# Means of the output weights on ScalarE instead of VectorE, two loads in other places, and new orders on every engine

**Profiler page.** One profiled execution on the slowest core, in us unless ns is written; L12 is line 12 of the kernel. 1 busy time (PEld: TensorE's weight loads), 2 busy tenths in 40 slices (PEclk: granted clock), 3 DMA queues, 4 the chain that ended last, 5 costly groups with the idle time before them and its releaser, 6 DMA issues.

```text
span 180.2 us, 3552 instructions
## 1 busy us (share of the span) xinstructions
PE 171.1 (95%) x1208; PEld 125.7 (70%) x1208; DVE 132.2 (73%) x302; ACT 117.2 (65%) x239; POOL 103.3 (57%) x157
## 2 busy tenths in 40 slices
PE   7989999979999999899999999999999999999990
PEld 7557686748735687588688687576867688888870
DVE  3498999996997586777138783176898996767971
ACT  3029719975557738596999564389736777789650
POOL 6042299975947419899987982075333884275000
PEclk9999999999999999999999999999999999999999
DMA  5999993000349964069990255711315568000347
GB/s 157 314 396 366 386 357 131 2 0 4 98 146 332 266 137 116 19 207 299 306 222 16 118 163 221 190 45 62 94 41 188 169 254 272 8 2 2 116 177 292
DMA packets 18050, 30.14 MB, mean 167 GB/s; under 512 B 3056, under 2 KB 8176, under 8 KB 17776
## 3 DMA queue, kind: packets, MB, share of 16 engines
q1 hardware_dynamic: 18032, 29.92, 52.0%
HBM read 19.95 MB, written 9.96 MB: 166 GB/s over the span
## 4 chain that ended last, share of the span: by engine, by line
PE 17%; DMA 14%; DVE 6%; ACT 5%; POOL 4%; SPq 4%; issue 3%; DVEq 0%; ACTq 0%
PE ps L486 15%; DMA x_scratch<-x_turned 4%; DMA hs<-hs_scratch 3%; POOL hst_lo L1576 3%; DMA hs_scratch<-hs_turned 3%; ACT stage L828 2%; DMA wk<-rz_scratch 2%; DVE xs L1239 2%; PE ps L504 2%; DMA x_turned<-x_scratch 2%; SPq L394 2%; SPq L373 2%; DVE hs_turned L1170 1%; ACT ps L889 1%; SPq L384 1%
## 5 line engine op out<-in xcount | busy, mean ns | idle before, releaser
L1570 POOL TENSOR_TENSOR attt_lo<-wk,attt_hi 128x512 fp32r<-128x512 f32 x16 | 21.4, 1356 | 12.1 <-ACT attt_hi L846 12.0
L486 PE MATMUL ps<-wo_hi,attt_hi 128*128 128x512 f32 x64 | 25.8, 403 | 0.3 <-POOL attt_lo L1570 0.3
L486 PE MATMUL ps<-wo_hi,attt_lo 128*128 128x512 f32 x64 | 25.3, 395 | 0.0
L486 PE MATMUL ps<-wo_lo,attt_hi 128*128 128x512 f32 x64 | 25.2, 394 | 0.0
L1566 POOL TENSOR_TENSOR xs<-xs,beta_bc 128x512 f32<-128x512 f32 x16 | 20.6, 1322 | 7.9 <-DMA beta_bc<-beta 6.8
L1212 DVE TENSOR_SCALAR stage<-stage,exp_max 128x1024 f32<-128x1024 f32 x16 | 12.8, 817 | 8.5 <-ACT stage L828 8.5
L809 ACT ACTIVATE hs<-xs,ln_bias,ln_rstd 128x512 f32<-128x512 f32 x16 | 12.1, 807 | 10.7 <-POOL ln_bias L1558 10.7
L815 ACT ACTIVATE q_sb<-ps,bq_sb 128x512 f32<-128x512 f32 x16 | 10.9, 683 | 12.2 <-PE ps L486 8.1
L828 ACT ACTIVATE stage<-ps 128x1024 f32<-128x1024 f32 x16 | 15.9, 1023 | 3.3 <-PE ps L586 3.3
L486 PE MATMUL ps<-hst_hi,wq_hi 128*128 128x512 f32 x44 | 17.8, 403 | 0.2 <-ACT q_sb L815 0.2
L486 PE MATMUL ps<-hst_hi,wq_lo 128*128 128x512 f32 x44 | 17.4, 395 | 0.0
(11 more groups left out here) (127 smaller groups left out, 403.0 us busy)
## 6 DMA issues: line engine op xcount, KB each, us to landing
wk<-rz_scratch SPq DMA_DIRECT2D x32, 128.0 KB, 2.8
out<-xs SPq DMA_DIRECT2D x16, 256.0 KB, 2.6
xs<-x SPq DMA_DIRECT2D x3, 1024.0 KB, 9.0
x_scratch<-x_turned SPq DMA_DIRECT2D x6, 512.0 KB, 3.1
x_turned<-x_scratch SPq DMA_DIRECT2D x24, 128.0 KB, 3.0
hs_scratch<-hs_turned SPq DMA_DIRECT2D x2, 1024.0 KB, 5.6
hs<-hs_scratch SPq DMA_DIRECT2D x8, 256.0 KB, 5.4
wk<-wk_t SPq DMA_DIRECT2D x4, 256.0 KB, 6.8
```

Of the source, the lines that this page charges most:

```text
L486: last = pe.matmul(dst, w, m, start=start and i == 0, stop=stop and i == n - 1, skip_group_check=unseen)
L1570: pool.tensor_tensor(attt_lo[:, :, c, :], att[:, c, :].rearrange("p (t n) -> p t n", t=NT), attt_hi[:, :, c, :].bitcast(F32), ALU.subtract ...
```

**Old kernel.**

| | before |
|---|---|
| median of 2 runs | 181.92 us (181.67 to 182.18) |
| profiled execution | 181.88 us |
| its span | 180.2 us |
| TensorE (PE) busy | 171.1 us, 95% |
| VectorE (DVE) busy | 132.2 us, 73% |
| ScalarE (ACT) busy | 117.2 us, 65% |
| GpSimd (POOL) busy | 103.3 us, 57% |
| granted TensorE clock | 0.999 of full speed |

**Reference program.**

```python
def _xattn(hs, at, mask, ...):                      # hs = layernorm(x), at = ctx
    q, k, v = proj(hs, Wq, bq), proj(at, Wk, bk), proj(at, Wv, bv)      # 16 heads of 32
    scores = clip(einsum('bhsd,bhtd->bhst', q, k) / sqrt(32), -50, 50)
    probs = softmax(clip(where(attend, scores, -10000.0), -50, 50))
    ctx = einsum('bhst,bhtd->bhsd', probs, v)       # heads put side by side: 512 columns
    delta = rs * (ctx @ Wo.T + bo)                  # rs = clip(residual_scale, 0, 0.3)
    mu = delta.mean(axis=-1, keepdims=True)
    var = jnp.mean((delta - mu) ** 2, axis=-1, keepdims=True)
    return (delta - mu) / jnp.sqrt(var + 1e-5) * ln_gamma + ln_beta

def _ffn(x, router_w, down_w, up_w):                # 8 experts of 16, the best 2 count
    gate = softmax(x @ router_w.T) * top2_mask
    a = silu(einsum('bth,eih->beti', x, down_w))
    return einsum('beth,bte->bth', einsum('beti,ehi->beth', a, up_w), gate)

# x (4, 512, 512), ctx (4, 64, 512), float32
x = x + _xattn(layernorm(x), ctx, mask, ...)
x = x + _ffn(layernorm(x), router_w, down_w, up_w)
```

**Modification.** ScalarE forms minus the mean of each row of `wo` (four chunks) and of `bo`, by a pass with a scale of -1/512 that accumulates along the row; its full result goes to a buffer that is overwritten later. VectorE no longer takes statistics of them (`bn_stats`, `bn_aggr`), and only adds the mean to `wo`. ScalarE also centres `bo`. The load of the second context chunk goes ahead of that of the first `wv` chunk, and the second `wk` chunk ahead of the second half of x. The lists of steps are permuted on all engines, over the whole kernel, and the table of PSUM banks is another one. No other computation is added or removed. The diff, cut to its core (the permutations after the first 60 us are left out, most of them exchanges of neighbours):

```diff
@@ semaphores and buffers @@
-        w_st = sb("w_st", [P, KC + 1, 6])
-        w_mv = sb("w_mv", [P, KC + 1, 2])
+        w_mean = sb("w_mean", [P, KC + 1])
@@ sync: loads, sends and stores @@
             ctx_load(0)
             wk_load(0)
+            ctx_load(1)
             wv_load(0)
-            ctx_load(1)
             x0_load(0)
             wv_load(1)
             ctx_load(2)
+            wk_load(1)
             x0_load(1)
-            wk_load(1)
...
@@ tensor: order of the first stages @@
             values(0)
             values(1)
             keys(1)
+            keys(2)
             hs_transpose(0, 0)
             hs_transpose(0, 1)
-            keys(2)
+            values(2)
+            keys(3)
             hs_transpose(0, 2)
             hs_transpose(0, 3)
-            values(2)
-            keys(3)
             values(3)
...
             query(0, 1)
             query(0, 2)
-            scores(0, 0)
             hs_transpose(1, 0)
+            query(0, 3)
             hs_transpose(1, 1)
-            query(0, 3)
             hs_transpose(1, 2)
             hs_transpose(1, 3)
+            scores(0, 0)
             expert_means()
+            query(1, 0)
             scores(0, 1)
-            query(1, 0)
             sums(0, 0)
+            weigh(0, 0)
+            query(1, 1)
             sums(0, 1)
-            query(1, 1)
+            scores(1, 0)
             query(1, 2)
-            weigh(0, 0)
-            scores(1, 0)
             weigh(0, 1)
             query(1, 3)
+            sums(1, 0)
             weigh(1, 0)
-            sums(1, 0)
             scores(1, 1)
             project(0, 0)
             project(0, 1)
             project(0, 2)
             project(0, 3)
+            sums(1, 1)
             weigh(1, 1)
-            sums(1, 1)
...
@@ scalar: new functions @@
+            def wo_mean(c):
+
+                if c == 0:
+                    act.wait_ge(wo_in, 16)
+                act.activation(wo_hi[:, c, :], wo_raw[:, c, :], ACT.Identity, scale=-1.0 / H,
+                               accum_out=w_mean[:, c:c + 1]).then_inc(wo_mean_ok, 1)
...
+            def bo_mean():
+                act.wait_ge(bo_in, 16)
+                act.activation(x1_turned[:, 0, 0:H], bo_bc[:, :], ACT.Identity, scale=-1.0 / H,
+                               accum_out=w_mean[:, KC:KC + 1]).then_inc(bo_mid_ok, 1)
+
+            def bo_centre():
+                act.wait_ge(bo_mid_ok, 1)
+                act.activation(bo_bc[:, :], bo_bc[:, :], ACT.Identity, bias=w_mean[:, KC:KC + 1]
+                               ).then_inc(bo_mid_ok, 1)
@@ scalar: order of the first stages @@
             query_out(0, 0)
+            wo_mean(0)
+            wo_mean(1)
             wo_high(0)
-            up_high()
+            query_out(0, 1)
             wo_high(1)
             hs_norm(1, 0)
-            query_out(0, 1)
-            wo_high(2)
             hs_norm(1, 1)
+            query_out(0, 2)
             hs_norm(1, 2)
-            query_out(0, 2)
             hs_norm(1, 3)
             hs_hi(1, 0)
+            up_high()
+            query_out(0, 3)
             hs_hi(1, 1)
+            hs_hi(1, 2)
+            hs_hi(1, 3)
+            wo_mean(2)
             exp_scores(0, 0)
             exp_scores(0, 1)
-            query_out(0, 3)
-            hs_hi(1, 2)
-            hs_hi(1, 3)
+            wo_high(2)
+            wo_mean(3)
+            bo_mean()
+            query_out(1, 0)
             exp_scores(0, 2)
             exp_scores(0, 3)
-            query_out(1, 0)
...
             wo_high(3)
+            bo_centre()
...
@@ vector: centring of the output weights @@
             def centre_wo(c):
-
-                if c == 0:
-                    dve.wait_ge(wo_in, 16)
-                dve.bn_stats(w_st[:, c, :], wo_raw[:, c, :]).then_inc(w_st_ok, 1)
-                hold(w_st_ok, c + 1)
-                dve.bn_aggr(w_mv[:, c, :], w_st[:, c, :]).then_inc(w_mv_ok, 1)
-                dve.wait_ge(w_mv_ok, c + 1)
-                dve.tensor_scalar(wo_raw[:, c, :], wo_raw[:, c, :], w_mv[:, c, 0:1], None, ALU.subtract
+                dve.wait_ge(wo_mean_ok, c + 1)
+                dve.tensor_scalar(wo_raw[:, c, :], wo_raw[:, c, :], w_mean[:, c:c + 1], None, ALU.add
                                   ).then_inc(wo_mid_ok, 1)
...
-            def centre_bo():
-                dve.wait_ge(bo_in, 16)
-                dve.bn_stats(w_st[:, KC, :], bo_bc[:, :]).then_inc(bo_mid_ok, 1)
-                dve.wait_ge(bo_mid_ok, 1)
-                dve.bn_aggr(w_mv[:, KC, :], w_st[:, KC, :]).then_inc(bo_mid_ok, 1)
-                dve.wait_ge(bo_mid_ok, 2)
-                dve.tensor_scalar(bo_bc[:, :], bo_bc[:, :], w_mv[:, KC, 0:1], None, ALU.subtract
-                                  ).then_inc(bo_mid_ok, 1)
-
@@ vector: order of the first stages @@
             clean_marks(1)
             clean_limited(1)
+            clean_finite(1)
             tile_stats(0, 0)
-            clean_finite(1)
...
             centre_wo(0)
             centre_wo(1)
-            centre_wo(2)
             value_blocks(0)
             value_blocks(1)
             tile_stats(2, 0)
             tile_stats(2, 1)
             hs_lo(1, 0)
+            tile_stats(2, 2)
             hs_lo(1, 1)
-            clip(0, 0)
-            tile_stats(2, 2)
             hs_lo(1, 2)
             hs_lo(1, 3)
+            centre_wo(2)
+            clip(0, 0)
...
```

More of the change, by code:

```diff
@@ L277, in build @@
         n_sq_ok, n_ve_ok, n_rstd_ok = sem("n_sq_ok"), sem("n_ve_ok"), sem("n_rstd_ok")
-        w_st_ok, w_mv_ok, wo_mid_ok, bo_mid_ok = sem("w_st_ok"), sem("w_mv_ok"), sem("wo_mid_ok"), sem("bo_mid_ok")
+        wo_mean_ok, wo_mid_ok, bo_mid_ok = sem("wo_mean_ok"), sem("wo_mid_ok"), sem("bo_mid_ok")
         tanh_ok, lmax_ok, lsub_ok, lexp_ok = sem("tanh_ok"), sem("lmax_ok"), sem("lsub_ok"), sem("lexp_ok")
@@ L437, in _ @@
             spread_in(1, 0)
+            spread_out(1, 1)
             x1_send(0, 0)
-            spread_out(1, 1)
             spread_in(1, 1)
@@ L461, in _ @@
             store(0, 1)
+            x1_send(2, 1)
             store(0, 2)
-            x1_send(2, 1)
             store(0, 3)
@@ L740, in _ @@
             project(2, 1)
+            sums(3, 1)
             weigh(3, 0)
-            sums(3, 1)
             project(2, 2)
@@ L746, in _ @@
             up(0, 1)
+            up(0, 2)
+            hid_transpose(1, 0)
             weigh(3, 1)
-            hid_transpose(1, 0)
-            up(0, 2)
             up(0, 3)
@@ L759, in _ @@
             project(3, 2)
-            project(3, 3)
             hid_transpose(1, 1)
             hid_transpose(2, 0)
+            project(3, 3)
+            up(1, 2)
             down(2, 2)
@@ L769, in _ @@
             down(3, 1)
-            up(1, 2)
             up(1, 3)
@@ L886, in seed @@
                 if (b, t) == (0, 0):
-                    act.wait_ge(bo_mid_ok, 3)
+                    act.wait_ge(bo_mid_ok, 2)
                 act.wait_ge(freeing[before[0]], banks.count(before))
@@ L977, in _ @@
             wo_high(3)
+            bo_centre()
+            exp_scores(1, 0)
+            att_hi(0, 0)
+            exp_scores(1, 1)
             query_out(1, 2)
-            att_hi(0, 0)
-            exp_scores(1, 0)
-            exp_scores(1, 1)
             att_hi(0, 1)
             att_hi(0, 2)
+            query_out(1, 3)
             att_hi(0, 3)
-            query_out(1, 3)
             seed(0, 0)
             exp_scores(1, 2)
-            exp_scores(1, 3)
             seed(0, 1)
             seed(0, 2)
+            exp_scores(1, 3)
+            projected_squares(0, 0)
             seed(0, 3)
-            projected_squares(0, 0)
             hs_hi(2, 0)
+            hs_hi(2, 1)
             projected_squares(0, 1)
-            hs_hi(2, 1)
             hs_hi(2, 2)
@@ L1001, in _ @@
             projected_squares(0, 3)
-            x1_squares(0, 1)
             hs_norm(3, 0)
             hs_norm(3, 1)
+            x1_squares(0, 1)
+            att_hi(1, 1)
             hs_norm(3, 2)
-            x1_squares(0, 2)
             query_out(2, 0)
             hs_norm(3, 3)
-            att_hi(1, 1)
+            x1_squares(0, 2)
+            query_out(2, 1)
             x1_squares(0, 3)
-            query_out(2, 1)
+            query_out(2, 2)
             att_hi(1, 2)
-            query_out(2, 2)
             x1_out(0, 0)
+            att_hi(1, 3)
             x1_out(0, 1)
-            att_hi(1, 3)
             query_out(2, 3)
@@ L1021, in _ @@
             seed(1, 2)
+            x1_out(0, 2)
             exp_scores(2, 1)
             seed(1, 3)
-            x1_out(0, 2)
+            x1_out(0, 3)
             projected_squares(1, 0)
-            x1_out(0, 3)
             down_scaled(0, 0)
@@ L1031, in _ @@
             projected_squares(1, 1)
+            hs_hi(3, 0)
             x1_squares(1, 0)
-            hs_hi(3, 0)
             hs_hi(3, 1)
             hs_hi(3, 2)
+            hs_hi(3, 3)
```

(109 more changed lines are left out.)

**Predicted.** The prediction took TensorE, busy for 171.1 of 180.2 us, to bound the kernel. From 181.9 us it took off 1.5 us of shortened waits and added 0.5 us of new ones: 180.9 us, range 179.5 to 182.5.

**After the run.** Slower: a run takes 1.6% more time than it did.

| | before | changed |
|---|---|---|
| median | 181.60 us (180.77 to 183.54, 10 runs) | 185.56 us (182.76 to 187.37, 11 runs) |
| ratio | | 1.0159, interval 1.0106 to 1.0213 |
| profiled execution, its span | 181.88 us, 180.2 us | 185.42 us, 183.7 us |
| TensorE busy, weight loads busy | 171.1 us, 70% | 172.4 us, 69% |
| mean granted clock | 0.999 | 0.986 |

The changed kernel is slower by 1.6%. The ratio compares undisturbed executions alone, so it is smaller than that of the medians.

What follows compares the result with a forecast made beforehand.

Steps and rivals of the forecast that it cites:

- the stage that was costed: The window from 30 to 40 us, where VectorE is busy for 9.6 us of 10 and ScalarE for 8.5.
- Step one: Two TensorE waits, ahead of batch 1's first query and the second values step, shrink: 1.1 + 0.4 = 1.5 us gained.
- the 0.7 us one: TensorE's wait ahead of the second values step, for the cleaned context; about half of it was to stay.
- Step two: TensorE, busy 171.1 of 180.2 us, bounds the whole kernel, so the 1.5 us gained shortens the total time.
- Step three: New small waits, 0.5 us: scores of batch 0 come later, their exponentials stand behind the mean passes on ScalarE.
- The way to the slower side: ScalarE's 5.8 us delay batch 0; TensorE waits some 2 us ahead of weigh steps and first projection; 183 us.

**Why the prediction was wrong.**

**The main cause of the measured 1.6%** is a stretch of ScalarE's order, far behind the stage that was costed. There the copy of a fetched x1 tile (x1 is the input with the attention added, turned by a round trip through DRAM) was moved ahead of an exponential and a seed (the copy of the bias into a PSUM bank), and the copy of the next tile ahead of the squares of projection (1, 0). With these two moves alone put back the kernel took 182.11 us, 1.0002 times the kernel before (0.9969 to 1.0035), against 1.0159 (1.0106 to 1.0213) with them. In the trace with them ScalarE stood idle for 2.58 us until the transfer landed, with 1.6 us of ready work behind it. The squares, scalings and gates that followed came 1.4 to 3.7 us later, and TensorE waited for 1.0 us ahead of a transpose and for 2.2 us ahead of the scores whose bank the late scaling frees. The two moves weren't tried one by one; in the trace the second delays the squares by 0.5 us.

A part of the two waits is not ScalarE's delay itself, but where it pushed VectorE. The gate multiplication ahead of the transpose ran into GpSimd's row of subtractions and took 1.44 us in place of 0.42; ending after 0.42 us, at 98.58 us, it would have been ready before TensorE, whose last projection step ended at 98.65. The residual ahead of the late scaling took 1.76 us in place of 0.90. By this estimate some 1.9 of the 3.2 us of waits are VectorE operations made longer.

**The clock took its share.** In the profiled execution of the changed kernel TensorE was busy for 2.1 us of the 4 between 98 and 102 us, and the granted clock then fell: 0.70 on the mean between 102 and 106 us and 0.87 between 106 and 110, a mixture of full clock and of time at the lower of its two levels, 1.2 GHz in place of 2.4. The row of the scores behind the wait shows it: 16 matmuls took 1.74 us in place of 1.11.

```profile
103.27 1.74 PE L585 MATMUL ps<-q_sb,k_sb 32*64 32x512 f32 x16 [2.17 <-DVE cen L1253]
```

From `query(3, 0)` to the next sums it went 6.73 us in place of 5.75. The two make 1.6 us, and with the 3.2 us of waits 4.8 of the 5.3 us that were lost from 85 to 112 us; the rest isn't accounted for. With ScalarE's moves and one exchange of VectorE put back, TensorE waited 1.8 us in one piece in this stretch and the granted clock stayed at 1.00. The Trainium skill, in "Perfetto Trace Analysis", section Matmul Optimizations, says that the matmul engine scales its power with its utilization, so matmuls should run back to back; the trace of the changed kernel agrees, with 2.1 us of work in 4 us and the 0.70 behind it.

**Step one, a gain of 1.5 us in the first 60 us from two waits: right for these waits, and in part luck for the sum.** The 1.2 us wait ahead of the first query of batch 1 is gone and the 0.7 us one is 0.4 us, as forecast, and the first projection starts 1.6 us earlier. But new waits of 0.2 to 0.3 us came up on the way, so that TensorE's idle time ahead of the first projection fell only from 3.7 to 2.7 us. The other 0.6 us come from the busy time of the same steps, 56.9 us before and 56.3 in the new order; the forecast had no term for it, and the traces don't say why. ScalarE's passes for the means took 0.64 us and 0.21 us for the accumulator, 0.85 us each, where 1.0 us had been forecast.

**Step two, that this gain reaches the end: wrong.** It accounts for a gain that didn't come, and not for the loss: with ScalarE's moves put back the kernel took 182.11 us, 1.2 us above the forecast of 180.9. The forecast took TensorE for the engine that sets the time, since it is busy for 171.1 of 180.2 us and the list of its waits is short. But a list of waits tells only who is late, not who is just in time. In the kernel before, the low parts of batch 3 end on GpSimd at 102.62 us and the query that needs them starts at 102.76 us, without a wait and with nothing to spare.

```profile
102.76 0.47 PE L486 MATMUL ps<-hst_hi,wq_hi 128*128 128x512 f32 x1
```

The chain of the kernel before leads to these low parts, in steps that TensorE has no part in (start, length); it then goes on with GpSimd's next steps and VectorE's, not with the query:

```profile
82.26 1.27 DVE hs_turned L1170 x2
83.55 4.98 DMA hs_scratch<-hs_turned
...
90.30 6.06 DMA hs<-hs_scratch
96.44 0.63 ACT hst_hi L839
97.14 5.48 POOL hst_lo L1576 x4
```

From 79 to 103 us the time runs through VectorE, a transpose by way of DRAM, ScalarE and GpSimd. That less work for TensorE wins nothing here is shown by the run with 1.9 us of it left out near 83 us: 0.9997 times the kernel before (0.9958 to 1.0037), with 1.2 us of waiting for ScalarE at once and 1.2 us for those low parts instead. And with ScalarE's moves put back, the changed kernel came to that query 0.9 us early and waited.

The Trainium skill, in "Perfetto Trace Analysis", section Identifying the Most-Contended Engine, holds the busy time of matmuls to be no good measure of how close a kernel is to its roofline, and wants, beside the share of the peak rate, the busy share of the weight loads looked at. The profile of the kernel before has 95% for the matmuls and 70% for the weight loads, and the run with less work agrees.

**Step three, 0.5 us for new waits: wrong, and this is the step that put the time outside the range.** The term was mis-sized and misplaced. It was put on the exponentials of batch 0, and those cost TensorE nothing that shows. What cost was 5.3 us between 85 and 112 us, waits and the clock behind them, from moves in the order of the steps that the forecast didn't price at all. With ScalarE's two moves put back the time was 182.11 us, inside the range of 179.5 to 182.5. The way to the slower side that it named, waits ahead of the weigh steps and the first projection, didn't occur: the first projection waited 0.5 us in place of 0.3.

**The rival on VectorE.** `residual(1, 1)` was moved ahead of `scaled(1, 2)`, the step that frees the bank TensorE waits for, and took 1.76 us where it had taken 0.90. Putting it back alone left the kernel at 1.0107 (1.0066 to 1.0148), and putting it back on top of ScalarE's moves gave 1.0045 (1.0002 to 1.0088), no better than the 1.0002 without it. So it isn't the main cause; whether it carries a part beside the others isn't settled, as 1.0107 and 1.0159 have overlapping intervals.

**What stays open.** ScalarE's moves and VectorE's exchange put into the kernel before cost nothing (1.0005, 0.9971 to 1.0039), so ScalarE's moves hurt only with the rest of the change, and which part of it they need was not tried. The length of ScalarE's wait is not fixed by the orders alone. The last transfer of the fetch was issued at 86.4 us in the changed kernel and landed 5.2 us later; with VectorE's exchange put back it was issued at 86.4 us too and landed 3.4 us later, and ScalarE waited 0.75 us. With both put into the kernel before it was issued at 86.5 us and took 3.7 us; in the other six traces the slowest of the four transfers took 3.5 to 5.6 us. One trace of each kernel can't tell what makes it long. The loads in other places and the other table of PSUM banks were not tried by themselves. Of the two things that hold the query of batch 3, the low parts on GpSimd and the bank freed by VectorE, the traces have now one and now the other last, 0.2 to 1.0 us apart; neither was shortened by itself.

**What to carry to other kernels.**

Before a lead on the busiest engine is counted, follow the chain of the profile to the next place where that engine meets another chain, and measure what is to spare there: a wait of zero may be a lead of zero. An order in which a step that needs a transfer stands ahead of ready work is a risk: here it cost nothing in one kernel and 1.6% in another, and the slowest transfer of the fetch took between 3.5 and 5.6 us from trace to trace. A change made mostly of exchanges of neighbours has to be read for such places over the whole kernel. When such a wait leaves TensorE idle for some microseconds, add what the clock takes behind it.

**What the runs showed of the hardware.**

The same VectorE multiplication of two SBUF operands (`hidden<-hidden,gate`, 128x256) took 0.42 us when it started ahead of GpSimd's four subtractions for the low parts, and 1.44 us when it started 0.12 us into them. With the orders of ScalarE and VectorE put back it took 1.54 us, with VectorE's alone 1.48. In these three traces it ended 1.56 to 1.58 us behind the start of GpSimd's first subtraction.

```profile
98.04 5.60 POOL L1582 TENSOR_TENSOR hst_lo<-hs,hst_hi 128x512 fp32r<-128x512 f32 x4
```

The residual of (1, 1), with two SBUF operands as well, took 0.90 us in the kernel before and 1.76 in the changed one, both times inside GpSimd's stretch, and 1.06 to 1.82 us in the seven others; just outside of that stretch a residual took 0.65 to 0.78 us. In all nine traces it ended 0.3 to 0.5 us behind the end of one of GpSimd's four subtractions, if each is put at a quarter of their stretch (an estimate). The multiplication that reads PSUM and one SBUF operand and writes `cen` took 0.68 us in the same stretch, 0.69 outside of it.

The Trainium skill, in "SBUF — State Buffer", section SBUF: two separate sides, describes the pair of SBUF ports that VectorE and GpSimd share as an exclusive lock, not a split of bandwidth, which a VectorE operation with two SBUF inputs contends for against a GpSimd operation that reads SBUF. The traces agree: the VectorE operations ended behind the end of one GpSimd operation of 1.4 us, and their extra time, 0.1 to 1.1 us, depended on where in it they started. So a small delay that pushes such a VectorE step into GpSimd's stretch can double or triple it.
